# One list scheduler for five engines, and indirect transfers three at a time

**Profile.** One profiled execution on the slowest core, in us unless ns is written; L12 is line 12 of the kernel. 1 busy time (PEld: TensorE's weight loads), 2 busy tenths in 40 slices (PEclk: granted clock), 3 DMA queues, 4 the chain that ended last, 5 costly groups with the idle time before them and its releaser, 6 DMA issues.

```text
span 751.6 us, 9062 instructions
## 1 busy us (share of the span) xinstructions
PE 530.5 (71%) x3223; PEld 350.3 (47%) x3223; DVE 387.7 (52%) x696; ACT 336.9 (45%) x500; POOL 135.1 (18%) x141
## 2 busy tenths in 40 slices
PE   3158846030189889898989989898398875778782
PEld 1045523010055455666757766665254553444451
DVE  3713765110067667345564445554276656655646
ACT  1064513000045544666667756674155533334553
POOL 3200006777300000000000000003400044444400
PEclk9659868555589999899999999999598999768987
DMA  7770001211010226155534454422101111212147
GB/s 208 167 298 1 3 21 39 74 52 52 30 23 22 50 75 176 23 163 149 148 80 126 138 146 122 123 65 65 42 15 45 38 51 50 64 51 51 30 135 229
DMA packets 64388, 64.60 MB, mean 86 GB/s; under 512 B 11064, under 2 KB 48056, under 8 KB 64088
## 3 DMA queue, kind: packets, MB, share of 16 engines
q1 hardware_dynamic: 53616, 47.89, 23.6%
q0 software_dynamic: 4096, 8.40, 4.0%
q10 hardware_dynamic: 6632, 7.74, 3.3%
HBM read 32.27 MB, written 21.24 MB: 71 GB/s over the span
## 4 chain that ended last, share of the span: by engine, by line
PE 47%; DVE 20%; another core or an unknown queue 9%; issue 9%; ACT 8%; ACTq 3%; DMA 1%; POOL 1%; DVEq 0%; SPq 0%; POOLq 0%
DVE row_max L847 9%; PE ring L510 9%; PE wide L550 6%; PE ring L605 5%; PE ring L595 5%; PE ring L530 4%; ACT probs L705 4%; PE ring L470 3%; PE ring L533 3%; PE ring L518 3%; DVE k_head L841 2%; PE ring L534 2%; DVE o_cols L860 1%; ACT xn L660 1%
## 5 line engine op out<-in xcount | busy, mean ns | idle before, releaser
L847 DVE TENSOR_REDUCE row_max<-ring 128x4 f32<-128x512 f32 (+2 forms) x192 | 197.9, 1044 | 217.4 <-PE ring L510 110.9
L705 ACT ACTIVATE probs<-ring 128x768 f32<-128x768 f32 (+1 forms) x192 | 167.5, 883 | 176.9 <-PE ring L530 95.5
L510 PE MATMUL ring<-k_head,q_stack 108*128 108x256 f32 (+2 forms) x512 | 140.0, 382 | 54.2 <-issue 26.0
L1042 POOL DMA_INDIRECT pair_in<-y_rows,place x64 | 61.1, 955 | 451.3 <-DMA y_rows<-work 319.6
L510 PEld LDWEIGHTS ring<-k_head,q_stack 108*128 108x128 f32 x512 | 92.4, 223 | 86.8 <-ACT probs L705 49.4
L530 PE MATMUL ring<-q_stack,k_head 128*128 128x512 f32 (+1 forms) x256 | 89.3, 433 | 13.8 <-DVE row_max L847 9.4
L550 PE MATMUL wide<-probs,v_cols 128*32 128x512 f32 (+3 forms) x1024 | 98.0, 481 | 0.4 <-ACT probs L705 0.4
L1030 POOL DMA_INDIRECT slot_rows<-xn,place x64 | 61.9, 967 | 97.0 <-DVE place L950 77.8
L533 PE MATMUL ring<-q_stack,k_head 128*128 128x256 f32 x128 | 44.9, 366 | 34.8 <-issue 29.9
L530 PEld LDWEIGHTS ring<-q_stack,k_head 128*128 128x128 f32 x256 | 44.6, 206 | 47.4 <-issue 20.4
L684 ACT COPY rows<-ring 8x512 f32<-8x512 f32 x32 | 18.4, 575 | 106.1 <-PE ring L518 55.5
(11 more groups left out here) (120 smaller groups left out, 547.5 us busy)
## 6 DMA issues: line engine op xcount, KB each, us to landing
area<-w_pack SPq DMA_DIRECT2D x39, 321.0 KB, 3.5
area<-slot_rows SPq DMA_DIRECT2D x39, 128.0 KB, 4.0
y_rows<-work SPq DMA_DIRECT2D x39, 128.0 KB, 2.0
k_stack<-roped_hi SPq DMA_DIRECT2D x64, 64.0 KB
q_stack<-roped_hi SPq DMA_DIRECT2D x64, 64.0 KB
slot_rows<-probs ACTq DMA_DIRECT2D x2, 2048.0 KB, 13.3
k_stack<-roped_lo SPq DMA_DIRECT2D x32, 64.0 KB
q_stack<-roped_lo SPq DMA_DIRECT2D x32, 64.0 KB
```

Source lines behind the costliest of these rows:

```text
L510: last = mm(ps[:, at // T, at % T:at % T + width], q_stack[0:MAX0, g, i * P:(i + 1) * P], k_head[0:MAX0, GH * g + r, 0:width], start=True, ...
L705: activation(probs[:, n % 2, 2 * half:2 * half + 2, lo:T], ps[:, :, lo:T], ACT.Exp, scale=SCALE).then_inc(exp_done, 1)
L847: reduce(row_max[:, g, i, heads[0]:heads[-1] + 1], ps[:, :, 0:(i + 1) * P], AX, ALU.max).then_inc(max_done, 1)
L1042: G.indirect_dma_start(pair_in[:, b % 2, which, t * E:(t + 1) * E], None, y_rows, bass.IndirectOffsetOnAxis(ap=place[:, which, at:at + 1], ...
```

**Old kernel.**

| | before |
|---|---|
| median of 3 runs | 744.5 us (743.71 to 747.18) |
| profiled execution, its own time | 753.45 us |
| profiled execution, span | 751.6 us |
| TensorE (PE) busy | 530.5 us, 71% |
| VectorE (DVE) busy | 387.7 us, 52% |
| ScalarE (ACT) busy | 336.9 us, 45% |
| GpSimd (POOL) busy | 135.1 us, 18% |
| mean granted TensorE clock | 0.841 |

**Reference program.**

```python
B, T, E = 8, 512, 128                      # 16 heads of 8, latent width 64, 8 experts, 2 per token
xn = layernorm(x)
q = rope(xn @ wq); lat = xn @ w_down; k = rope(lat @ wk_up); v = lat @ wv_up
scores = q @ k.T / sqrt(8), where page(key) <= page(query)          # pages of 32 tokens
s = softmax(scores) @ v @ wo
logits = silu(xn @ rw1 + rb1) @ rw2 + rb2                           # 8 experts
w = softmax over the two largest logits
ffn = xn + sum_e w[e] * (silu(xn @ ew1[e] + eb1[e]) @ ew2[e] + eb2[e])   # hidden width 256
out = x + s * silu(ffn)
```

**Change tried.** Every engine now gets an order of its own. A list (agenda) gives each step of each engine a place in windows, an assumed cost and the tasks that must precede it; a greedy scheduler picks the next step of each engine from the next sixteen on its list and hands out the three pairs of PSUM banks as they come free in its own reckoning. The 64 scatters and the 64 gathers become 22 chunks each, of three transfers at most, and a chunk waits for one particular value product: scatters from window 4 on (before: in window 1), gathers from window 23 on (before: from window 20). Bursts are placed 1.28 windows apart from 11.23 on (before: one a window from 9 on). The routers of batches 1 to 7 move from ahead of the first window into the windows, with a buffer of their own for their transposed tokens, and row statistics are computed in three parts where there were two. The packing transfers are issued as six steps spread over the windows, two of them still ahead of it. Zeroing takes five transfers from a smaller blank tile, and the ranks wait for it instead of the first exponential.

```diff
--- before.py
+++ after.py
...
+CHUNK = 3
+NCHUNK = -(-2 * BT // CHUNK)
+EARLY = 6
+NPACK, NZERO = 6, 5
+ROUTED = (0, 1, 4, B)
+BANKS = {"x_cols": 1, "proj": 2, "values": 1, "router": 1, "logits": 1, "max": 2, "scores": 2, "neg_max": 1, "out_rows": 2,
+         "out_cols": 1, "project": 1, "ranks": 2, "slots_in": 2, "layer1": 2, "layer2": 2}
+ENGINES = ("pe", "act", "dve", "sp", "pool")
+AT = dict(proj=(-0.59, -0.39, 0.57, 1.45, 1.65, 2.45), router=(0.15, 0.12), heads=-1.58, max=-1.71, max_step=0.1, neg=-1.38, pv=0.64,
+          stats=-1.88, route=2.42, scatter=4, burst=(11.23, 1.28), load=0.94, gather=23)
+LOOK, DRIFT = 16, 0.09
+HELD = {"act": 3, "dve": 2}
...
+def agenda():
+
+    todo = []
+
+    def add(place, engine, step, cost, *after):
+        todo.append((place, len(todo), engine, step, cost, after))
+
+    def job(place, step, cost, drain, drain_cost, *after, drain_after=()):
...
+    def chunk(kind, place, first, c, *after):
+        add(place, "pool", (kind, c, 0), 1.27 * len(chunk_of(c)), (pv_at(first + c), 0.2), *after)
...
+    for k in range(NZERO):
+        add(0.1 + 0.2 * k, "act", ("zero", k, 0), 0.7)
+    for k in range(NPACK):
+        add((-1.89, -1.88)[k] if k < HALVES else 0.8 * k - 0.4, "act", ("pack", k, 0), (6.0, 4.0)[k] if k < HALVES else 1.3)
...
+        routing = -1.9 if b == 0 else AT["router"][0] + AT["router"][1] * b
+        xn = ("act", ("norm", b, 0)) if b else ("dve", ("norm", 0, 0))
+        if b:
+            add(routing - 0.01, "act", ("norm", b, 0), 1.55, (("pool", ("stats", ROUTED[group_of(b)], 0)), 0.1))
+        job(routing, ("x_cols", b, 0), 0.5, "act", 0.62, (xn, 0.1),
+            *([(("pe", ("router", b - 1, 0)), 0)] if b >= 2 else []))
+        r_at = routing + 0.01 if b else -0.95
+        job(r_at, ("router", b, 0), 0.95, "act", 0.7, (("act", ("x_cols", b, 0)), 0.1),
+            *([(("pe", ("logits", b - 2, 0)), 0)] if b >= 2 else []))
+        job(r_at + 0.01, ("logits", b, 0), 0.9, "dve", 0.2, (("act", ("router", b, 0)), 0.1))
...
+                for half in range(2):
+                    job(at + j / 3 + 0.08 * half, ("scores", b, 2 * n + half), 0.41 if j == 1 else 0.53, "act",
+                        0.82 if j else 1.03, (("sp", ("neg", b, g)), 2.0),
+                        *([(("act", ("exp_table", 0, 0)), 0)] if b == n == 0 else []),
+                        drain_after=[(pv_at(NSTEP * b + n - 2), 0.2)] if NSTEP * b + n >= 2 else ())
+                add(at + j / 3 + AT["pv"], "pe", ("pv", b, n), (0.95, 0.75, 0.9)[j], (("act", ("scores", b, 2 * n + 1)), 0.1),
...
+    for c in range(NCHUNK):
+        chunk("scatter", AT["scatter"] + c / 3, 3 * AT["scatter"], c, *([(("dve", ("places", 0, 0)), 0.1)] if c == 0 else []))
+        chunk("gather", AT["gather"] + c / 3, 3 * AT["gather"], c,
+              *([(("sp", ("store_rows", NBURST - 1, 0)), 2.5)] if c == 0 else []),
+              *[(("dve", ("combine", b - 2, 0)), 0.1) for b in range(2, B) if 2 * TT * b in chunk_of(c)])
...
-    seq, route = opening(), list(ROUTE)
-    for b in range(B):
-        for g in range(NG):
-            seq += window(b, g, route)
...
+    todo = agenda()
+    spec = {(engine, step): (cost, after) for _, _, engine, step, cost, after in todo}
+    assert len(spec) == len(todo)
+    left = {e: [step for _, _, engine, step, _, _ in todo if engine == e] for e in ENGINES}
+    drain = {step: e for e, step in spec if step[0] in BANKS and e != "pe"}
+    pairs, holder, held = [0.0] * (NBANK // 2), [None] * (NBANK // 2), {}
+    order, place, freed = {e: [] for e in ENGINES}, {}, {}
+    free, done, silu = dict.fromkeys(ENGINES, 0.0), {}, None
+
+    def candidate(e):
+        best, kinds = None, set()
+        for i, step in enumerate(left[e][:LOOK if e != "pool" else 1]):
+            if step[0] in kinds:
+                continue
+            kinds.add(step[0])
+            if e == "act" and silu is not None and step[0] not in ("layer1", "gate", "exp_table"):
+                continue
+            after = spec[e, step][1]
+            if any(task not in done for task, _ in after):
+                continue
+            t = max([free[e]] + [done[task] + lag for task, lag in after])
+            if e == "pe" and step in drain:
+                open_at = [p for p in pairs if p is not None]
+                if not open_at or sum(r == drain[step] for r in held.values()) >= HELD[drain[step]]:
+                    continue
+                t = max(t, min(open_at))
+            if best is None or t + DRIFT * i < best[0]:
+                best = (t + DRIFT * i, t, e, step)
+        return best
+
+    while any(left.values()):
+        picks = [c for c in map(candidate, ENGINES) if c]
+        assert picks, {e: left[e][:3] for e in ENGINES}
+        _, t, e, step = min(picks, key=lambda c: c[1])
+        left[e].remove(step)
+        order[e].append(step)
+        free[e] = done[e, step] = t + spec[e, step][0]
+        if e == "act":
+            silu = step if step[0] == "silu_table" else None if step[0] == "exp_table" else silu
+        if e == "pe" and step in drain:
+            k = min((p, i) for i, p in enumerate(pairs) if p is not None)[1]
+            pairs[k], held[step] = None, drain[step]
+            place[step], freed[step], holder[k] = slice(2 * k, 2 * k + BANKS[step[0]]), holder[k], step
+        elif step in held and e == held[step]:
+            pairs[place[step].start // 2] = free[e] + 0.15
+            del held[step]
+    return order, place, freed, done
...
-        def run(do):
-            for kind, b, n in STEPS:
-                if kind in do:
-                    do[kind](b, n)
...
+        def walk(engine, do):
+            for kind, b, n in ORDER[engine]:
+                do[kind](b, n)
...
+            def pack(k, n):
+                if k < HALVES:
+                    act.dma_start(w_pack[:, :, B1 + k:B1 + k + 1], eb1[:, k * P:(k + 1) * P].unsqueeze(2),
+                                  allow_slow_non_contiguous=True).then_inc(s_pack, 16)
+                elif k < 2 * HALVES:
+                    f = k - HALVES
                     act.dma_start(w_pack[:, :, HID + f * E:HID + f * E + E],
-                                 ew2[:, f * P:(f + 1) * P, :]).then_inc(s_pack, 16)
-                    act.dma_start(w_pack[:, :, B1 + f:B1 + f + 1],
-                                 eb1[:, f * P:(f + 1) * P].unsqueeze(2), allow_slow_non_contiguous=True).then_inc(s_pack, 16)
-                act.dma_start(w_pack[:, :, B2:B2 + E], eb2.unsqueeze(1).to_broadcast([NE, P, E])).then_inc(s_pack, 16)
-                act.wait_ge(prep_pool, 2)
+                                  ew2[:, f * P:(f + 1) * P, :]).then_inc(s_pack, 16)
+                elif k == 2 * HALVES:
+                    act.dma_start(w_pack[:, :, 0:HID], ew1).then_inc(s_pack, 16)
+                else:
+                    act.dma_start(w_pack[:, :, B2:B2 + E], eb2.unsqueeze(1).to_broadcast([NE, P, E])).then_inc(s_pack, 16)
...
-                act.dma_start(w_pack[:, :, 0:HID], ew1).then_inc(s_pack, 16)
-                for f in range(HALVES):
...
-                if b == 0 and e == 0:
-                    act.wait_ge(zeroed, 16 * -(-(NTILE * ROWS // P * E) // ZERO))
...
-            def scatter(b, n):
-
-                pool.wait_ge(place_ready, 1)
-                pool.wait_ge(zeroed, 16 * -(-(NTILE * ROWS // P * E) // ZERO))
-                pool.wait_ge(xn_ready, B)
-                for t in range(BT):
-                    for which in range(2):
-                        G.indirect_dma_start(slot_rows, bass.IndirectOffsetOnAxis(ap=place[:, which, t:t + 1], axis=0),
-                                             xn[:, t, :], None).then_inc(scattered, 16)
-
-            def gather(b, n):
-
-                if b == 0:
+            def scatter(c, n):
+
+                if c == 0:
+                    pool.wait_ge(place_ready, 1)
+                    pool.wait_ge(zeroed, 16 * NZERO)
+                    pool.wait_ge(xn_ready, B)
+                pool.wait_ge(pv_done, 3 * AT["scatter"] + c + 1)
+                for t, which in (divmod(k, 2) for k in chunk_of(c)):
+                    G.indirect_dma_start(slot_rows, bass.IndirectOffsetOnAxis(ap=place[:, which, t:t + 1], axis=0),
+                                         xn[:, t, :], None).then_inc(scattered, 16)
+
+            def gather(c, n):
+
+                if c == 0:
                     pool.wait_ge(y_stored, 16 * NTILE)
-                if b >= 2:
-                    pool.wait_ge(mixed, b - 1)
-                for t in range(TT):
-                    for which in range(2):
-                        at = TT * b + t
-                        G.indirect_dma_start(pair_in[:, b % 2, which, t * E:(t + 1) * E], None, y_rows,
-                                             bass.IndirectOffsetOnAxis(ap=place[:, which, at:at + 1],
-                                                                       axis=0)).then_inc(pairs_in[b % 2], 16)
-
```

(106 more changed lines are left out.)

134 lines of the change are left out of this document (115 added, 19 removed).

**Effect.** Faster: a run takes 21.8% less time than it did.

The kernel after took 585.28 us (median of 4 runs, 580.41 to 595.38), the kernel before 745.84 us beside it: a ratio of 0.782 (0.776 to 0.789), 160.6 us less. The ratio leaves out the slowest of the four, a run of 595.38 us with a granted clock of 0.916 where the other three had 0.935 to 0.938. The predicted 655 us lies 70 us above the measured time, and the lower end of the range, 622 us, 37 us above it.

What follows compares the result with a forecast made beforehand. Outside a hole at the scatters, the relay of attention between TensorE, ScalarE and VectorE was taken as the bound. From 744.5 us, 70 us for waits and 20 us for the opening were subtracted, giving 655 us, range 622 to 705.

Steps and rivals of the forecast that it cites:

- Long series hold up the other engines, chunks of three mostly don't: Scatters and gathers: waits begin after 8 to 10 us of sending; threes last 3.8 us, so most of 105 us goes.
- The five waits of 74 us at the scatters: Chain of waits in the hole at 130 to 200 us: 20.90, 9.61, 33.61 us and two shorter ones.
- The gain of 70 us from that: Scatters and gathers sent in threes behind TensorE products: 70 us of waits gained, 35 us left.
- 105 us of waits: Old kernel's chain waits during indirect transfers: 74 us at the scatters and 31 us at the gathers.
- The opening, 20 us: Before the first large exponentials: packing and seven routers move into windows, starting these 35 us earlier; 16 us returns, net 20.
- A better order of steps is worth little where TensorE is near 90% busy; I count nothing: Outside the hole, TensorE busy 52.6 of 60 us at 540 to 600 us: reordering steps counted as no gain.
- The rival, that every transfer costs the others its own time however it is spread: All indirect transfers: threes only spread a 161 us stall, giving about 780 us; chance of slower 0.06.

**Why the prediction was wrong.**

The main cause of the measured 160.6 us is twofold. Cutting the series of indirect transfers into threes is worth 93.3 us in the new kernel (with its waits between chunks taken away it took 678.6 us instead of 585.3 us) and 59.5 us in the old one (690.6 against 750.1 us). The new orders of the steps, with all that moves in them (banks, bursts, packing, zeroing, routers), are worth the rest: 71.5 us with the transfers still in series (678.6 against 750.1 us), 105 us with them in threes (585.3 against 690.6 us). These sums start from 750.1 us, which the old kernel took beside those runs, and not from 745.84 us, so they come to 164.8 us. The two help each other by about 34 us. A likely part of that is windows 3 to 8: the hand-made list lost 19.8 us there to the threes that ran through it, and the new kernel, with 42 transfers in them, took 86.2 us, against 87.4 us in the old one without any.

- Long series hold up the other engines, chunks of three mostly don't: right. The five waits of 74 us at the scatters became waits of 2 to 4 us each. With chunks of eight in the old kernel, released by the same number of products for each transfer, the time was 19.8 us longer than with threes, so the length of a series counts and not only the amount sent. One number of that step was misread: the first scatter starts at 115.9 us and not at 120 us, so the first wait, at 128.3 us, comes 12.4 us and some nine transfers into the series, not 8.3 us. In the new kernel in series it came after 5.7 us, so no fixed time can be given.
- The gain of 70 us from that, 105 us of waits less 35 us left over: about right for the old order, which gained 59.5 us, and 23 us too small for the new one, where it is worth 93.3 us. Leaving something was right: the chain of the new kernel still holds 25.6 us of such waits of 2 us and more, and 95.4 us with the transfers in series. That is 70 us less waiting, as predicted; the other 23 us of the 93.3 lie outside these waits, 8 us of them perhaps in TensorE's busy time (507.2 us in series, 499.0 us in threes), and the rest is open.
- The opening, 20 us: the size is right, window 0 ends 19.4 us earlier (83.7 against 103.1 us). The way was half wrong. The routers of the later batches did not leave the opening: all eight still precede the first exponentials on TensorE, and the first exponentials start at 75.5 us against 81.1 us, 5.6 us earlier and not 35 us; the ones "near 125 us", at 125.9 us, are the first of window 2. What did change is ScalarE's issuing: four packing transfers went to 63.8 to 91.4 us, and the five zeroing transfers were spread over it instead of following one another. With both issued in one series at the start again, the new kernel took 596.2 us, 10.9 us more, and its window 0 ended 10.8 us later. The other 9 us of window 0 were not taken apart.
- "A better order of steps is worth little where TensorE is near 90% busy; I count nothing": this is the step that failed, and the largest error: a term put at nothing that measured 71.5 us with the transfers in series and 105 us with them in threes, some 20 us of which the prediction had counted apart as the opening. It took a stretch between two gathers, 540 to 600 us with TensorE busy 52.6 of 60 us, for the whole. From window 19 on TensorE was busy 162.4 of 216.6 us, and from window 9 to 31 it idled 69.6 us. The order mattered everywhere: with the same list, costs and chunks, but each engine made to take its list's first possible step instead of one that could start sooner, the new kernel took 632.9 us, 47.6 us more, 31 us of them from window 9 on. From window 9 on the new orders cut TensorE's idle time to 30.4 us and, beside that, its busy time by 25.0 us. Its granted clock rose there (0.83 to 0.94 in windows 19 to 31), and 24 of 2313 products moved to earlier stages, which is some 4 us by the mean time of a product there, an estimate. TensorE's busy time was read as a floor, and it was not one.
- The rival, that every transfer costs the others its own time however it is spread: fell with the old kernel in threes, which took 690.6 us where the rival says about as much as before or more.

What the orders gave beyond the 47.6 us of overtaking and the 10.9 us of issuing (about 47 us of 105, if the terms add) was not taken apart further. Placing the bursts 1.28 windows apart does not explain it by itself: in the old list in threes it made the kernel 18 us slower (708.7 against 690.6 us). Banks given to whoever needs them next, and where maxima and head copies stand in a window, remain as candidates and were not tried alone.

**What to carry to other kernels.**

Look for long runs of indirect transfers in a kernel whose engines signal one another often: if all of them stand while GpSimd sends, cut the run into short chunks (three did better than eight), each released by the progress of the main work. Whether mere pauses between the chunks would do as well was not tried. Before counting the order of steps as worth nothing, subtract TensorE's busy time from every stage, not from the best one, and remember that busy time at a lower clock can shrink when idle time does (530.5 to 499.0 us here). Letting a ready step overtake one whose data has not come was worth 47.6 us here, two thirds of it in the stages where attention and the experts' work meet.

**What the runs showed of the hardware.**

While 64 indirect transfers went out one each 1.27 us in the old kernel, the engines that waited for TensorE's products went on at steps of about 5 us and then not for 34 us, though by the trace, where the ends of products are modelled, the products were long over. TensorE itself went on within 0.1 us of the ScalarE operation that it waited for (150.13 and 150.18 us). In the chain of waits the first such wait began 12.4 us after the first transfer in the old kernel and 5.7 us after it in the new one in series, and the last ended 6 to 8 us after the sending (old kernel: sending from 115.9 us to 197.0 us, last wait to 204.8 us; new kernel in series: sending from 130.0 to 211.6 us, last wait to 217.6 us). GpSimd itself was not slowed. The traces name the releaser as remote or unknown. What in the chip comes late, TensorE's signals or the products themselves, was not shown, and the cause stays open. The second surprise was ScalarE: while its queue issued packing and zeroing transfers for 25.7 us it started no computation. Five zeroing transfers of up to 1,024 KB took 13.72 us to issue with the transfer engines at 1.00, and most of them 0.33 us each where they were spread.
